# Writing a graph's count matrix during the attention pass, not in a stage of its own

### Which function is being tuned?

```python
edge_index = jnp.stack([src, dst])
h = jnp.maximum(_layernorm(x), 0.0)
x = x + _L0_gnn_ref(h, edge_attr_5, ..., edge_index)   # attention, 3 heads
h = jnp.maximum(_layernorm(x), 0.0)
x = x + _L1_gnn_ref(h, edge_index)                     # three mean steps
...
# _L0: per head
logits = a_src[src] + a_dst[dst] + a_edge
logits = jnp.where(logits >= 0, logits, NEG_SLOPE * logits)
lmax = jax.ops.segment_max(logits, dst, num_segments=N)
ex = jnp.exp(logits - lmax[dst])
alpha = ex / jax.ops.segment_sum(ex, dst, num_segments=N)[dst]
out = jax.ops.segment_sum(alpha[:, :, None] * xs[src], dst, num_segments=N)
# _L1: three times
summed = jax.ops.segment_sum(x[src], dst, num_nodes)
x = summed / jnp.maximum(counts, 1.0)[:, None]
```

### What does the change do?

`phase_adjacency` is gone. Its preparation of keys and cells, and the first 96 counts, move to `phase_dest`; the load of `fill` there waits for the cells. In the attention pass the matrix is cleared in the first 84 chunks in larger pieces, and each of the other 112 chunks gets 7 counts on VectorE and, two chunks later, 7 writes on GpSimd (the columns of run 0). GpSimd's program is written out without a loop, takes its indices from `m.src`, and waits for VectorE directly; ScalarE's copy of the indices is gone. Of run 1, 48 columns are written behind the last gather of the pass, and 736 behind the gathers of `phase_gat_out`, with 688 counts dealt over VectorE's program there. Counts of run 1 look only at the columns up to their own.

```diff
+WINDOW = 8
+GATE = WINDOW // 2
 GATES = RUN // GATE
+BATCH = 7
+LATE = CHUNKS - RUN // BATCH
+LAG = 2
+EARLY, TAIL = 24, 12
-CLEAR = NPAD * WCOL // P // CHUNKS
+CLEAR = NPAD * WCOL // P // LATE
...
+    def count(self, nc, run, at, upto, slot):
+
+        return nc.vector.tensor_scalar(self.same[:, slot, 0:upto], self.key[:, run, 0:upto], self.query[:, run, at], 0.0, ALU.is_equal, ALU.add,
+                                       accum_out=self.value[:, run, at])
+
+    def write(self, pool, d, run, e):
+
+        return pool.indirect_dma_start(d["adj"], bass.IndirectOffsetOnAxis(self.cell[:, run, e:e + 1], 0), self.value[:, run, e:e + 1], None)
...
# phase_dest, sync
             sp.wait_ge(scattered, 16 * NB)
+            sp.wait_ge(cells_ready, 1)
             sp.dma_start(fill[:, :, :], rows(d["filled4"])).then_inc(loaded, 16)
...
# phase_dest, vector: behind the preparation of the cells and the logits
+            for k in range(EARLY):
+                if k >= 2:
+                    dve.wait_ge(counted, k - 1)
+                for e in range(k * GATE, (k + 1) * GATE):
+                    last = g.count(nc, 1, slice(e, e + 1), e + 1, e % WINDOW)
+                last.then_inc(counted, 1)
...
# phase_gat, gpsimd
-            gather_pass(pool, rows, index, d["table0"], TW, index_ready, rows_in)
+
+            def batch(k):
+                pool.wait_ge(counted, k + 2)
+                if k >= 1:
+                    pool.wait_ge(written, 16 * BATCH * k)
+                for e in range(k * BATCH, (k + 1) * BATCH):
+                    g.write(pool, d, 0, e).then_inc(written, 16)
+            for c in range(CHUNKS):
+                b = c % BUFS
+                pool.wait_ge(scaled_ready, items(c, HEADS - 1, HEADS * BUFS))
+                for u in range(U):
+                    pool.indirect_dma_start(rows[:, b, u * TW:(u + 1) * TW], None, d["table0"],
+                                            bass.IndirectOffsetOnAxis(m.src[:, c * U + u:c * U + u + 1], 0)).then_inc(rows_in[b], 16)
+                if c == LATE:
+                    pool.wait_ge(emptied, 16 * LATE)
+                if c >= LATE + LAG:
+                    batch(c - LATE - LAG)
+            for k in range(TAIL):
+                if k % (TAIL // LAG) == 0:
+                    batch(CHUNKS - LATE - LAG + k // (TAIL // LAG))
+                if k >= 2:
+                    pool.wait_ge(ahead[k % 2], 16 * GATE * (k // 2))
+                for e in range(k * GATE, (k + 1) * GATE):
+                    g.write(pool, d, 1, e).then_inc(ahead[k % 2], 16)
...
# phase_gat, vector, at the end of a chunk
+                if late:
+                    c, r, b = stage(k, j, 0)
+                    dve.wait_ge(counted, c - LATE + 1)
+                    for i in range(BATCH):
+                        ins = g.count(nc, 0, bass.ds((c - LATE) * BATCH + i, 1), RUN, i)
+                    ins.then_inc(counted, 1)
...
# phase_gat_out, gpsimd, behind its 49 gathers
+            for k in range(TAIL, GATES):
+                if k >= EARLY:
+                    pool.wait_ge(counted, k - EARLY + 1)
+                if k >= TAIL + 2:
+                    pool.wait_ge(written[k % 2], 16 * GATE * ((k - TAIL) // 2))
+                for e in range(k * GATE, (k + 1) * GATE):
+                    graph.write(pool, d, 1, e).then_inc(written[k % 2], 16)
```

More of the change, by code:

```diff
@@ L58 @@
 RUN = TILES // RUNS
-GATE = 8
+WINDOW = 8
+GATE = WINDOW // 2
 GATES = RUN // GATE
+BATCH = 7
+LATE = CHUNKS - RUN // BATCH
+LAG = 2
+EARLY, TAIL = 24, 12
 WCOL = (NB + RUNS) * P
@@ L94, in __init__ @@
         self.logit = s.sb("logit", [P, TILES, HEADS])
+class Graph:
+    def __init__(self, s):
+        self.key, self.query = s.sb("key", [P, RUNS, RUN]), s.sb("query", [P, RUNS, RUN])
+        self.cell, self.value = s.sb("cell", [P, RUNS, RUN], I32), s.sb("value", [P, RUNS, RUN], F16)
+        self.same = s.sb("same", [P, WINDOW, RUN], BF16)
+    def count(self, nc, run, at, upto, slot):
[3 more added lines that the diff above has]
+        return pool.indirect_dma_start(d["adj"], bass.IndirectOffsetOnAxis(self.cell[:, run, e:e + 1], 0), self.value[:, run, e:e + 1], None)
 class Memory:
@@ L131, in loop_steps, with split_steps @@
         body(step // BUFS, step % BUFS)
+def split_steps(eng, body, skew):
+    first, middle = max(1, -(-skew // BUFS)), LATE // BUFS
+    for step in range(first * BUFS):
+        body(step // BUFS, step % BUFS, False)
+    with eng.Fori(first, middle) as k:
+        for j in range(BUFS):
+            body(k, j, False)
+    with eng.Fori(middle, LOOPS) as k:
+        for j in range(BUFS):
+            body(k, j, True)
+    for step in range(CHUNKS, CHUNKS + skew):
+        body(step // BUFS, step % BUFS, False)
 def stage(k, j, skew):
@@ L152, in flags_row @@
     return part.unsqueeze(0).broadcast_to([parts, *part.shape])
[L155 to L164, removed]
 class Scope:
@@ L275, in load_features, with phase_table @@
     sp.dma_start(m.x[LASTP:LASTP + 1, 0:LASTB, :], d["x"][LASTP * NB:N, :].rearrange("(p b) w -> p b w", b=LASTB)).then_inc(sem, 16)
-def phase_table(nc, m, d, edge):
+def phase_table(nc, m, d, edge, graph):
     with ExitStack() as ctx:
@@ L301, in phase_table @@
         firsts = s.sb("firsts", [P, GROUPS], I32)
-        tiles = s.sb("tiles", [P, NB + 1, GROUP], I32)
+        tiles = graph.same[:, :, :].rearrange("p a e -> p (a e)").bitcast(I32)[:, 0:(NB + 1) * GROUP].rearrange("p (b e) -> p b e", e=GROUP)
         edges = s.sb("edges", [P, NB + 1, P], I32)
@@ L306, in phase_table @@
         begin, degree, none, pos = s.sb("begin", [P, NB + 1]), s.sb("degree", [P, NB]), s.sb("none", [P, NB]), s.sb("pos", [P, NB])
-        zeros = s.sb("zeros", [P, ROWT * ROWP])
+        zeros = graph.key[:, :, :].rearrange("p r e -> p (r e)")
         where = s.sb("where", [P, 2, NB + 1], I32)
@@ L464, in _, with phase_dest @@
             dve.sem_inc(starts_ready, 1)
-def phase_dest(nc, m, d, edge):
+def phase_dest(nc, m, d, edge, g):
     with ExitStack() as ctx:
         s = Scope(nc, ctx, "de")
-        fill = s.sb("fill", [ROWP, ROWE, AW])
+        scratch = s.sb("scratch", [P, ROWE * AW])
+        fill = scratch[0:ROWP, :].rearrange("p (e w) -> p e w", w=AW)
+        before, pad, border = s.sb("before", [P, RUNS], I32), s.sb("pad", [P, WINDOW]), s.sb("border", [P, RUNS])
+        edges_in, pad_made, cells_ready, counted = (s.sem(n) for n in ("edges_in", "pad_made", "cells_ready", "counted"))
+        by_run = lambda t: t.rearrange("p (r e) -> p r e", r=RUNS)
+        real = lambda i: by_run(scratch[:, i * TILES:(i + 1) * TILES])
+        whole_no = lambda i: by_run(scratch[:, i * TILES:(i + 1) * TILES].bitcast(I32))
         sums = s.sb("sums", [ROWP, ROWE, AW])
@@ L497, in _ @@
             sp.dma_start(first_dst[:, :], d["dst_rows"][1:1 + ROWS].rearrange("(p e) -> p e", p=ROWP)[:, 0:2]).then_inc(first_in, 16)
+            sp.dma_start(whole_no(0), d["src_runs"].rearrange("(p r e) -> p r e", p=P, r=RUNS)).then_inc(edges_in, 16)
+            sp.dma_start(whole_no(1), d["dst_rows"][1:1 + ROWS].rearrange("(p r e) -> p r e", p=P, r=RUNS)).then_inc(edges_in, 16)
+            with nc.allow_non_contiguous_dma(reason="one edge of a run"):
+                sp.dma_start(before[:, :], d["dst_rows"][0:ROWS].rearrange("(p r e) -> p r e", p=P, r=RUNS)[:, :, 0]).then_inc(edges_in, 16)
             sp.dma_start(keep[:, :], d["flags"][KEEP, :].rearrange("(p e) -> p e", p=ROWP)).then_inc(keep_in, 16)
@@ L508, in _ @@
         def _(pool):
+            nc.gpsimd.iota(pad[:, :], pattern=[[1, WINDOW]], base=N, channel_multiplier=0,
+                           allow_small_or_imprecise_dtypes=True).then_inc(pad_made, 1)
             pool.wait_ge(value_ready, 1)
@@ L575, in _ @@
                 nc.vector.tensor_tensor_scan(sums[:, :, hd], keep[:, :], logit_r[:, hd, :], carry[:, hd:hd + 1], ALU.mult, ALU.add).then_inc(sums_ready, 1)
+            src, dst, key, query = whole_no(0), whole_no(1), g.key[:, :, :], g.query[:, :, :]
+            one, flag, again = real(2), real(3), real(4)
+            dve.wait_ge(edges_in, 48)
+            dve.wait_ge(pad_made, 1)
+            link(nc.vector.tensor_copy(m.run_end[:, :], before[:, :]))
+            link(nc.vector.memset(one, 1.0))
@@ new lines, in _ @@
+            link(nc.vector.memset(flag[:, :, 0:1], 0.0))
+            link(nc.vector.tensor_tensor(flag[:, :, 1:RUN], dst[:, :, 0:RUN - 1], dst[:, :, 1:RUN], ALU.not_equal))
+            for r in range(RUNS):
+                link(nc.vector.tensor_tensor_scan(g.key[:, r, :], one[:, r, :], flag[:, r, :], 0.0, ALU.mult, ALU.add))
+            link(nc.vector.scalar_tensor_tensor(key, key, float(NPAD), src, ALU.mult, ALU.add))
+            link(nc.vector.memset(again, 0.0))
+            for o in range(1, WINDOW):
+                link(nc.vector.tensor_tensor(flag[:, :, 0:RUN - o], g.key[:, :, 0:RUN - o], g.key[:, :, o:RUN], ALU.is_equal))
```

(138 more changed lines are left out.)

### What did one profiled run look like?

One profiled execution on the slowest core, in us unless ns is written; L12 is line 12 of the kernel. 1 busy time (PEld: TensorE's weight loads), 2 busy tenths in 40 slices (PEclk: granted clock), 3 DMA queues, 4 the chain that ended last, 5 costly groups with the idle time before them and its releaser, 6 DMA issues. The chain is left out here.

```text
span 8790.1 us, 83854 instructions
## 1 busy us (share of the span) xinstructions
PE 4075.1 (46%) x22218; PEld 2598.7 (30%) x22218; DVE 5013.6 (57%) x8401; ACT 838.6 (10%) x2508; POOL 4954.9 (56%) x5062
## 2 busy tenths in 40 slices
PE   1056766666675200000000099963444444445999
PEld 1045555555554100000000044432222222221224
DVE  4379999999995799999950000012333333334554
ACT  0012222222221000000000000001111111110000
POOL 3677777777772177777777600027777777762000
PEclk9667777777775555555555599976666666667998
DMA  3145555555551000000000098834343333333332
GB/s 115 41 141 168 174 170 173 175 172 172 174 170 56 8 0 0 0 0 0 0 0 0 15 383 320 318 132 104 105 105 105 105 105 105 105 95 104 121 117 76
DMA packets 464221, 974.50 MB, mean 111 GB/s; under 512 B 164166, under 2 KB 249950, under 8 KB 443735
## 3 DMA queue, kind: packets, MB, share of 16 engines
q1 hardware_dynamic: 299744, 842.77, 26.3%
q0 software_dynamic: 162448, 119.90, 8.8%
q10 hardware_dynamic: 1872, 9.84, 0.3%
HBM read 598.99 MB, written 373.05 MB: 111 GB/s over the span
## 5 line engine op out<-in xcount | busy, mean ns | idle before, releaser
L162 POOL DMA_INDIRECT ga_rows<-table,ga_index x1568 | 1585.9, 1011 | 611.1 <-issue 464.7
L1180 POOL DMA_INDIRECT adj<-ad_value,ad_cell x1568 | 1501.2, 957 | 558.8 <-issue 492.5
L1088 POOL DMA_INDIRECT em_rows<-table,em_index x1568 | 1479.3, 943 | 486.9 <-issue 451.4
L1265 PE MATMUL li_acc<-li_adj,li_parts 128*64 128x512 f16 (+1 forms) x5733 | 673.2, 371 | 2172.5 <-DMA li_adj<-adj 2150.6
L1165 DVE TENSOR_SCALAR_CACHE_REDUCE ad_same<-ad_key,ad_query 128x784 bf16<-128x784 f32 x1568 | 1489.7, 1027 | 0.0
L1265 PEld LDWEIGHTS li_acc<-li_adj,li_parts 128*64 128x64 bf16 x5733 | 343.4, 109 | 2500.9 <-issue 2156.0
L1616 DVE TENSOR_TENSOR_SCAN em_run<-em_flags,em_run,em_ps_m 128x512 f32<-128x512 bf16 x196 | 250.8, 1280 | 1335.5 <-PE em_ps_m L1597 1335.5
L798 DVE TENSOR_TENSOR_SCAN ga_run<-ga_keep,ga_entry,ga_ps_r 128x512 f32<-128x512 bf16 x588 | 721.2, 1267 | 148.3 <-PE ga_ps_r L1072 133.1
L1072 PE MATMUL em_ps_r<-all_ident,em_rows 128*128 128x128 f32 x784 | 218.5, 434 | 1120.3 <-DMA em_rows<-table,em_index 1120.3
L1072 PE MATMUL ga_ps_r<-all_ident,ga_scaled 128*128 128x128 f32 x2352 | 543.5, 398 | 141.9 <-DVE ga_run L798 141.9
L1838 DVE TENSOR_TENSOR dt_prod<-dt_ps_s,dt_adj 128x512 f32<-128x512 f32 (+1 forms) x637 | 403.7, 675 | 302.9 <-PE dt_ps_s L1770 282.7
(11 more groups left out here) (342 smaller groups left out, 6090.3 us busy)
## 6 DMA issues: line engine op xcount, KB each, us to landing
li_adj<-adj SPq DMA_DIRECT2D x147, 1632.0 KB, 8.9
sums_heads<-ga_back SPq DMA_DIRECT2D x196, 800.0 KB
adj<-ga_empty SPq DMA_DIRECT2D x196, 408.0 KB, 3.2
filled<-ga_zeros SPq DMA_DIRECT2D x196, 256.0 KB, 2.1
em_fill<-filled SPq DMA_DIRECT2D x196, 256.0 KB, 3.5
em_flags<-flags SPq DMA_DIRECT2D x392, 128.0 KB, 3.5
sums<-em_back SPq DMA_DIRECT2D x196, 256.0 KB, 2.1
dt_adj<-adj SPq DMA_DIRECT2D x49, 896.0 KB, 4.7
```

What stands on the lines that cost most here:

```text
L162: pool.indirect_dma_start(rows[:, b, u * width:(u + 1) * width], None, table, bass.IndirectOffsetOnAxis(index[:, b, u:u + 1], 0)).then_inc ...
L1088: pool.indirect_dma_start(rows[:, b, slot(u) * D:(slot(u) + 1) * D], None, table, bass.IndirectOffsetOnAxis(index[:, b, u:u + 1], 0)).then ...
L1180: pool.indirect_dma_start(d["adj"], bass.IndirectOffsetOnAxis(cell[:, r, e:e + 1], 0), value[:, r, e:e + 1], None).then_inc(written[r], 16)
L1265: last = nc.tensor.matmul(acc[out, bank, 0:span(k)], parts[:, h, i, :], adj[:, q % ABUFS, k * CHUNK:k * CHUNK + span(k)], start=i == 0 and ...
```

### How fast was the old version?

| | |
|---|---|
| median of 3 runs | 8798.05 us |
| profiled execution: time, span | 8791.91 us, 8790.1 us |
| busy share of the span: TensorE, VectorE, GpSimd | 46%, 57%, 56% |
| first to last write of the count matrix | 3030.9 to 5027.3 us |
| gathers of the attention pass | 1568, mean 1011 ns |
| writes of the count matrix | 1568, mean 957 ns |

### What happened to the run time?

The edit saved 3.0% of the run time.

The changed kernel takes 8524.38 us (median of four runs, 8517.54 to 8528.33), the kernel before beside it 8796.1 us. The ratio is 0.9695, 95% interval 0.9673 to 0.9717: 272 us less. The profiled execution spans 8515.8 us, where the one before spanned 8790.1 us.

What follows compares the result with a forecast made beforehand. GpSimd was taken to set the late chunks and count stage, with idle time to fill. 2000 us go and 1705 come, about 290 us saved, less 20 for imbalance: 8530 us, between 8450 and 8640.

Steps and rivals of the forecast that it cites:

- The balance, forecast as 2000 us that go and 1705 that come: Whole change: 2000 us go and 945 + 30 + 695 + 35 = 1705 us come, about 290 us saved.
- The attention stage's end with the writes behind it: Behind the pass: 49 gathers (64 us), 736 writes (935 us) and 25 us for slowing, about 1025 us.
- GpSimd sets a chunk with 8 gathers and 7 writes, at 19.5 us: In 112 pass chunks GpSimd needs 19.4 us, VectorE 17.7; taken as 19.5, or 945 us added to the pass.
- VectorE's own work in the attention stage's end slows GpSimd by 25 us: In the attention stage's end, VectorE's work there slows GpSimd, for which 25 us were added.
- The last writes behind the pass add 30 us: At the pass's end: the last 62 writes take 79 us, some 30 us beyond the drain.
- The preparation and the early counts cost 35 us ahead of the pass: Ahead of the pass: preparation of the cells and 96 short counts move there, partly into waits, 35 us more.
- some imbalance in the chunks: In the chunks: a reserve that takes back 20 us of the estimated saving.
- The strongest way to a slower kernel: Late chunks: VectorE's doubled work slows GpSimd, 25 us a chunk, 620 us added, about 9150 us; slower by over 0.5%: 0.05.
- The loop that GpSimd lost: GpSimd's program in the attention pass, written out without a loop: the prediction gave it no term.

### Why was the prediction right in the whole, with several steps mis-sized?

**The main cause.** About 272 us went because GpSimd no longer stands still between the attention pass and the writes of the count matrix, as it did for some 275 us before: the last gather of the attention stage's end started at 2754.6 us and the first write at 3030.9 us. It was not saved in the pass itself. Three runs part it. With the 784 writes and counts taken out of the chunks of the pass and put behind all other writes, the ratio was 0.9697 against 0.9695: dealing writes over the chunks brought nothing that could be measured (the interval leaves some 26 us either way). With the 736 writes of the matrix's second half behind the own work of the attention stage's end instead of beside it the kernel took 8682.81 us, 158 us more, and GpSimd stood still for 212 us. With only the preparation of the cells moved ahead of the pass it took 8753.1 us, 55 us less than before. 158 + 55 = 213 us. Of the rest, some 60 us, the 48 writes behind the last gather of the pass bring about 38, by two traces: with them the time to the next stage's first gather was 73.0 us and without them 49.7, so they cost 23 us there and spare the stage behind an estimated 61 us (48 x 1.28, the mean step from write to write in the run without them). No run moved those alone. The last 20 us or so are within what the intervals leave open.

**The balance, forecast as 2000 us that go and 1705 that come.** This step held, by its sum. The prediction put 8.4 us more into each of 112 chunks of the pass (8 gathers each), 945 us, and the pass grew by 946 us. The attention stage's end with the writes behind it was to take 1025 us and took 1051.

**GpSimd sets a chunk with 8 gathers and 7 writes, at 19.5 us.** The engine was right. Without the writes a chunk took 17.4 us and GpSimd waited for VectorE; without the counts VectorE's wait for rows grew by 6 us and GpSimd still waited for nobody. The size was 0.3 us low: 19.83 us, as a gather took 1.053 us instead of the 1.011 us of the kernel before and a write 0.977 instead of 0.957. Without the counts a chunk took 19.3 us, so it is the counts that make the difference, though GpSimd does not wait for them. That the pass still grew by the forecast 945 us is luck: of the 112 batches of writes 109 stand ahead of the last gather, and 109 x 8.7 us is again 948. The sum also counts 14 writes twice, in the 112 chunks and among the last 62 of the next step.

**VectorE's own work in the attention stage's end slows GpSimd by 25 us.** Mis-sized: 736 writes took 1018 ns beside that work and 957 when put behind it, which is 45 us. In the trace of the changed kernel 37 of the 736 took over 1.05 us, they make up 44 of these 45 us, and each of them ran beside a tensor_tensor of that work.

**The last writes behind the pass add 30 us.** Mis-sized: 53 us. Behind the last gather come 69 writes and not 62, as the last chunk's own batch follows it, 90 us with their issue, and 11.7 us until the next stage's first gather.

**The preparation and the early counts cost 35 us ahead of the pass.** Mis-sized the other way: 22 us. The two stages at the end, forecast to fall from 2330 to 1025 us, fell by 1291 and not 1305 us. These errors, +14 in the two stages, +23 in the drain, +1 in the pass, -13 here and -4 in the rest, make 21 us. The prediction had set 20 us aside for "some imbalance in the chunks", but the chunks missed by 1 us and the errors lie elsewhere: that 8530 came so near to 8524 is luck.

**The strongest way to a slower kernel,** 25 us a chunk because VectorE's doubled work slows every indirect DMA to 1.37 us, did not come: a chunk took 19.83 us. The counts themselves do not hold GpSimd up. The timeline of a late chunk of the changed kernel shows writes under running counts at 0.96 us:

```profile
2006.27 1.03 DVE L112 TENSOR_SCALAR_CACHE_REDUCE gr_same<-gr_key,gr_query 128x784 bf16<-128x784 f32 x1
2006.45 0.96 POOL L117 DMA_INDIRECT adj<-gr_value,gr_cell  x1 [0.30 <-issue]
...
2008.17 1.02 DVE L112 TENSOR_SCALAR_CACHE_REDUCE gr_same<-gr_key,gr_query 128x784 bf16<-128x784 f32 x1
...
2008.98 0.96 POOL L117 DMA_INDIRECT adj<-gr_value,gr_cell  x1 [0.30 <-issue]
```

From 1500 to 3300 us 390 writes ran beside counts alone; they took 0.958 us in the mean and none over 0.975. In the kernel before, the 405 writes behind VectorE's last count took 0.957 us beside an idle VectorE.

The Trainium skill, SBUF — State Buffer, section "Who interferes with whom", says that a VectorE instruction with at most one SBUF input, outside VectorE's two-port modes, leaves GpSimd alone, and that the form of tensor_scalar that writes out its accumulator does not enter those modes. The trace agrees, with these 0.96 us.

**The loop that GpSimd lost** was rightly given no term: GpSimd's gathers written out without a loop, in the kernel before and with nothing else changed, left the time at a ratio of 1.0.

### What carries over to other kernels?

When an engine's issue is the scarce thing, add up where it stands still, stretch by stretch, before dealing its work out: here GpSimd waited 146.4 us in the 196 chunks of the pass, 0.7 us a chunk, for 8.97 us of writes, and the free time lay between the stages. Work put into the balanced loop only moved the time; work put beside a stage in which its engine idled filled 212 us, at the price of 45 us by which the writes grew longer. Errors of opposite sign and a reserve can make a good total, so check each term against the trace even when the time comes out.

### What did the runs show of the hardware?

GpSimd's indirect DMAs are held by some VectorE instructions and not by others. The timeline of the changed kernel in the layer norms, POOL and DVE (start us, us):

```profile
4077.37 3.42 DVE L1170 TENSOR_TENSOR go_y<-go_y,go_vec 128x3136 f32<-128x3136 f32 x1
4078.47 3.15 POOL L117 DMA_INDIRECT adj<-gr_value,gr_cell  x1 [0.30 <-issue]
...
4084.29 3.42 DVE L238 TENSOR_REDUCE go_stat<-all_x 128x49 f32<-128x3136 f32 x1
4085.39 0.96 POOL L117 DMA_INDIRECT adj<-gr_value,gr_cell  x1 [0.31 <-issue]
...
4099.34 3.43 DVE L246 TENSOR_TENSOR all_h<-all_h,go_stat 128x3136 f32<-128x3136 f32 x1
4099.78 4.94 POOL L117 DMA_INDIRECT adj<-gr_value,gr_cell  x1 [0.31 <-issue]
4102.80 1.79 DVE L1173 TENSOR_SCALAR all_h<-all_h 128x3136 f32<-128x3136 f32 x1
```

Under a tensor_tensor with both inputs in SBUF the first write takes until that instruction has ended and 0.8 us more (3.15 us). Under a tensor_reduce as long the second takes 0.96 us. The third, with a plain tensor_scalar next in line behind a tensor_tensor, ended 0.1 us after the tensor_scalar (4.94 us). The Trainium skill, SBUF — State Buffer, section "Who interferes with whom", has the rule that two SBUF inputs contend with a GpSimd instruction that reads SBUF, and the loser blocks entirely; the first write, which reads its cells and counts from SBUF, agrees.

In the pass, too, the long ones stand beside such instructions of the attention itself, the scan of `top` and the product `scaled`, whose two inputs lie in SBUF:

```profile
2000.33 1.21 DVE L920 TENSOR_TENSOR_SCAN ga_top<-ga_flags,ga_running 6x512 f32<-6x512 bf16 x1
2000.59 1.71 POOL L733 DMA_INDIRECT ga_rows<-table,all_src  x1 [0.30 <-issue]
...
2011.97 1.89 DVE L889 TENSOR_TENSOR ga_scaled<-ga_rows,ga_weight 128x512 f32<-128x512 f32 x3
2012.79 1.30 POOL L733 DMA_INDIRECT ga_rows<-table,all_src  x1 [0.30 <-issue]
```

By the starts and ends in the traces, 1500 to 3300 us, every gather and every write that took over 1.1 us overlaps one of these two, though not every one that overlaps them is that long:

| how many took over 1.1 us | changed kernel | without the counts |
|---|---|---|
| gathers beside `scaled` | 70 of 199 | none beside it |
| gathers beside `top` only | 64 of 104 | 40 of 174 |
| writes beside `scaled` | 0 of 1 | 58 of 231 |
| writes beside `top` only | 19 of 20 | none beside it |
| beside neither | 0 of 1037 | 0 of 993 |

What the long ones take beyond the usual 0.94 and 0.96 us is 0.90 us a chunk with the counts and 0.36 us without, and the difference is the 0.5 us by which the chunk got shorter. So the counts cost GpSimd time by shifting which of its instructions meet `scaled` and `top`: this makes the gathers dearer (1.053 against 0.973 us) and the writes a little cheaper (0.977 against 0.994). No run moved `scaled` or `top` alone, so that these two hold GpSimd rests on the overlap of every long one, and not on an experiment.

In the chunks with writes the granted clock of TensorE, each time a mean over stretches at its two levels of 1.2 and 2.4 GHz, fell from 0.74 to 0.60 while its busy time fell from 274 of 400 us to 227 of 500. No cost of it shows there, as GpSimd set the pace and waited for nobody.
